# Moving two context loads ahead of the expert weights, and a GpSimd product behind a norm, in a two-layer gated decoder

## The chip, the cores and the metric

The kernel runs on one core of a Trainium2 chip. The core has TensorE (matmuls), VectorE, ScalarE, GpSimd and SyncE. Each engine works through its own list of instructions and waits for the others on semaphores. SyncE issues most transfers between main memory and the on-chip memory; GpSimd issues the indirect ones. In the profile they are PE, DVE, ACT, POOL and SP; SPq and POOLq are the queues from which SyncE and GpSimd issue. The metric is the time of one execution in microseconds (us), and of several runs the median.

## What is computed

The input x has 64 sequences of 128 tokens with 128 features; a context has 64 x 77 tokens of 128 features. Four residual blocks follow each other, each behind a layer norm and scaled by the tanh of a gate:

```
x = x + tanh(g_xattn[0]) * L0_xattn(layernorm(x), ctx, mask)   # relu projections, softmax, weighted sum of ctx
x = x + tanh(g_ffn[0])   * L0_ffn(layernorm(x))                # 8 experts, top 2, and a shared expert
x = x + tanh(g_xattn[1]) * L1_xattn(layernorm(x), ctx)         # decoder layer: self-attention on the diagonal,
                                                               # 8-head cross-attention, feed-forward; 3 inner norms
x = x + tanh(g_ffn[1])   * L1_ffn(layernorm(x))                # quantised linear, convolution over 3 tokens, linear
```

In the decoder layer the diagonal mask makes the self-attention a linear map. With y1, y2 and y3 for the three sums in it, the inner layers are n1 = norm(y1), n2 = norm(y2), n3 = norm(y3), each with a gain and a bias.

## The kernel before

All of x stays on the chip. The 64 sequences are worked on in 16 groups of four. The stages are: the first attention block; the expert block (routing and shared expert first, then 40 tiles of routed rows); the decoder layer; and the last block, which starts before the decoder layer has ended. Between the first two, and between the second and third, all engines meet (`end_phase`, L62), so the slowest engine sets the begin of the next stage. Each engine's order is written out by hand.

**First stage.** A pair of groups is one pass of a loop (`over_pairs`, L28). For each group SyncE loads x, the context (`ctxs`, for scores) and the mask (`load`). It loads the context a second time (`load_values`, into `ctxv`, two buffers), which TensorE multiplies with the probabilities into `psO` (`attend`, L544). VectorE then adds the result to x (`residual`, L683). A value load into a used buffer waits until the weighted sum of the group two before is done (`o_done`). In the last pass SyncE issues the value loads of groups 12 and 13, then all weights of the expert block (`load_experts_weights`, L144 to L159: the gate weights, then up weights, then down weights), and behind the loop the value loads of groups 14 and 15 (L458 to L459).

**Begin of the second stage.** SyncE issues the key and value weights of the decoder layer (L915) and the first contexts (L902). ScalarE splits the shared up weights into two parts (L1256), for which all up weights must have come. TensorE turns the key weights (L1057), then the first context (L1064), and computes the routing. GpSimd writes each row twice into a table in main memory with indirect transfers (`scatter`, L1418), eight for a group; this begins when the first group's rows have their places.

**Decoder layer.** The order is a software pipeline: in step k (`group(k)`), an engine works on several groups, so group k - 1 is in its first norms while group k - 3 is in its second and k - 4 in its third. A norm (`lean_moments`, L296 to L306) has VectorE compute means and variances with two tiny operations at its end, the negated mean (L305) and variance plus epsilon (L306). GpSimd (`lean_pool`, L313 and L315) raises to the power -1/2 and forms the shift; ScalarE (`lean_apply`, L322) applies both. Norm 0 is of x, norm 1 of y1, norm 2 of y2, norm 3 of y3. Beside these GpSimd fetches the routed rows of group k by eight indirect transfers (`fetch`, L2545, two at a time), sums the two rows of each token (`sum_routed`, L2553), and multiplies n1 and n2 with their gains (`residual1`, L2561, and `residual2`, L2568) and n3 in `last` (L2576, L2578). VectorE adds the summed rows to x at the end of its step (`add_routed`, L2663). Steps 0 to 15 fetch; `residual2` runs in steps 3 to 18, `norm(1, ...)` in steps 1 to 16, `last` from step 5 on.

Of the kernel before, what the change touches and what calls it, by code (L numbers as in the profile page):

```python
# [22 lines left out]
def later(g, n):  # L23

    return not isinstance(g, int) or g >= n


def over_pairs(eng, pairs, prepare, work, peeled=1):  # L28

    prepare(0)
    for p in range(peeled):
        work(p, p + 1)
    if peeled < pairs - 1:
        with eng.Fori(peeled, pairs - 1) as p:
            work(p, p + 1)
    work(pairs - 1, None)


def flamingo_gated(nc, x, ctx_tokens, mask, g_xattn, g_ffn, W, diagonal, gate_w, wg, wu, wd, swg, swu, swd,
# [31 lines left out]
    with top:  # L74
# [16 lines left out]

        weights_b = ExitStack()
        E, _, INTER = wg.shape
        SH = swg.shape[1]
        ST = -(-SH // P)
# [48 lines left out]
        def load_experts_weights(sp):  # L144
            sp.dma_start(gwn[:, :], gate_w).then_inc(router_loaded, 16)
            for k, (w, ws) in enumerate(((wg, swg), (wu, swu))):
                sp.dma_start(wsn[:, k, 0:SH], ws).then_inc(up_loaded, 16)
                for at, part in ((k * P, slice(0, P)), (V0 + k * RB, slice(P, INTER))):
                    n = part.stop - part.start
                    sp.dma_start(wel[:, :, at:at + n].bitcast(F32), w[:, :, part].rearrange("e h i -> h e i"))\  # L150
                      .then_inc(up_loaded, 16)
            full = SH // P
            sp.dma_start(dsn[:, 0:full, :], swd[0:full * P, :].rearrange("(j p) d -> p j d", p=P))\
              .then_inc(down_loaded, 16)
            sp.dma_start(dsn[0:SH - full * P, full, :], swd[full * P:SH, :]).then_inc(down_loaded, 16)
            sp.dma_start(d0l[:, :, :].bitcast(F32), wd[:, 0:P, :].rearrange("e i d -> i e d"))\
              .then_inc(down_loaded, 16)
            for at in (0, RB):
                sp.dma_start(d1n[at:at + R0, :, :], wd[:, P:INTER, :].rearrange("e i d -> i e d"))\  # L159
                  .then_inc(down_loaded, 16)  # L160
# [147 lines left out]
        def lean_pool(pool, g, slot, tiles, sems):  # L308

            _, _, vareps, rstd_t, shift_t, negmean = (t[:, slot] for t in tiles)  # L310
            _, _, moments, rstd, shift, _ = sems
            pool.wait_ge(moments, g + 1)
            pool.tensor_tensor(rstd_t, vareps, half_neg[:, :], ALU.pow).then_inc(rstd, 1)  # L313
            pool.wait_ge(rstd, g + 1)
            pool.tensor_tensor(shift_t, negmean, rstd_t, ALU.mult).then_inc(shift, 1)  # L315
# [22 lines left out]
        with ExitStack() as st:  # L338
# [74 lines left out]
            with nc.Block() as block:  # L413
                @block.sync
                def _(sp):
                    sp.dma_start(Wn[:, :], W).then_inc(w_loaded, 16)
                    sp.dma_start(diag[:, :], diagonal.rearrange("(h a) -> h a", a=1)).then_inc(w_loaded, 16)
                    sp.dma_start(graw[:, 0:2], g_xattn.partition_broadcast(P)).then_inc(gates_loaded, 16)
                    sp.dma_start(graw[:, 2:4], g_ffn.partition_broadcast(P)).then_inc(gates_loaded, 16)

                    def load(g, p, slot):
                        if later(g, 2):
                            sp.wait_ge(x_loaded[slot], 16 * p)
                            sp.wait_ge(cT_done, g - 1)
                            sp.wait_ge(mask_ready, g - 1)
                        b0 = g * GB
                        sp.dma_start(X[:, bass.ds(b0, GB), :], x[bass.ds(b0, GB), :, :].rearrange("b s d -> s b d"))\
                          .then_inc(x_loaded[slot], 16)
                        sp.dma_start(ctxs[:, slot, :, :],
                                     ctx_tokens[bass.ds(b0, GB), :, :].rearrange("b m d -> m b d"))\  # L430
                          .then_inc(ctx_loaded[slot], 16)
                        sp.dma_start(mski[:, slot, :].rearrange("p (b m) -> p b m", b=GB),
                                     mask[bass.ds(b0, GB), :].partition_broadcast(P)).then_inc(mask_loaded[slot], 16)

                    def load_values(g, p, slot):
                        if later(g, 2):
                            sp.wait_ge(ctxv_loaded[slot], 16 * p)
                            sp.wait_ge(o_done, g - 1)
                        sp.dma_start(ctxv[:, slot, :, :],
                                     ctx_tokens[bass.ds(g * GB, GB), :, :].rearrange("b m d -> m b d"))\  # L440
                          .then_inc(ctxv_loaded[slot], 16)

                    def prepare(p):
                        for slot in range(2):
                            load(slot, 0, slot)

                    def work(p, ahead):

                        for slot in range(2):
                            if not (isinstance(p, int) and p == 0):  # L450
                                load_values(2 * p - 2 + slot, p - 1, slot)
                            if ahead is not None:
                                load(2 * ahead + slot, ahead, slot)
                        if ahead is None:
                            load_experts_weights(sp)

                    over_pairs(sp, PAIRS, prepare, work, peeled=2)
                    for slot in range(2):  # L458
                        load_values(NG - 2 + slot, PAIRS - 1, slot)  # L459

                @block.gpsimd
                def _(pool):
# [247 lines left out]
        with ExitStack() as st:  # L710
# [181 lines left out]
            def on(g):  # L892

                return 0 <= g < NG
# [898 lines left out]
        with ExitStack() as st:  # L1793
# [192 lines left out]
            with nc.Block() as block:  # L1986
# [550 lines left out]
                def _(pool):  # L2537

                    def fetch(c, g, half):

                        if g >= 2:
                            pool.wait_ge(yr_ready, g - 1)
                            pool.wait_ge(xr_ready, g - 1)
                        for b in (2 * half, 2 * half + 1):
                            pool.indirect_dma_start(  # L2545
                                out=yr[:, g % 2, c, b, :], out_offset=None, in_=ys,
                                in_offset=bass.IndirectOffsetOnAxis(
                                    ap=homes[:, c, g * GB + b:g * GB + b + 1], axis=0)).then_inc(got[g % 2], 16)
# [31 lines left out]
                    def norm(i, g):  # L2580
                        lean_pool(pool, g, g % 2, lns[i], sems[i])

                    def group(k):
                        if k == 0:
                            constants()
                        if k == NG + 2:
                            pool.wait_ge(xr_ready, NG)
                            d_norm(0, 0)
                        if on(k - 1):
                            sum_routed(k - 1)  # L2590
                        if on(k):
                            fetch(0, k, 0)
                        if on(k - 1):
                            norm(0, k - 1)
                        if on(k - 5):
                            last(k - 5)
                        if k == 4:
                            pads()
                        if on(k):
                            fetch(1, k, 0)  # L2600
                        if on(k - 3):
                            norm(2, k - 3)
                        if k == NG + 2:
                            d_norm(1, 1)
                        if on(k):
                            fetch(0, k, 1)
                        if on(k - 3):
                            residual2(k - 3)
                        if on(k - 1):
                            norm(1, k - 1)  # L2610
                        if on(k):
                            fetch(1, k, 1)
                        if on(k - 4):
                            norm(3, k - 4)
                        if on(k - 1):
                            residual1(k - 1)

                    def constants():
                        pool.memset(pr[:, :, HM:HM + 1], 0.0).then_inc(pads_zeroed, 1)
                        pool.memset(ones[:, :], 1.0)  # L2620
                        pool.memset(ones_bf[:, :], 1.0)
                        pool.memset(big[:, :], BIG).then_inc(ones_ready, 1)
# [431 lines left out]
```

## Time and profile before

| | |
|---|---|
| runs | 1156.54, 1156.83, 1153.14 us; median 1156.54 |
| profiled execution | 1158.96 us, of which its span 1157.3 us |
| TensorE, matmuls | 989.0 us busy, 85% of the span |
| VectorE | 937.8 us, 81% |
| ScalarE | 766.5 us, 66% |
| GpSimd | 620.9 us, 54% |
| mean granted TensorE clock | 0.948 of full speed |

The span reaches from the first to the last instruction; the time of an execution is a little longer. Busy time counts work, not waiting; it averages over four stages that differ. In a timeline row the two numbers are start and duration in us, then come engine, line, operation and operands; the bracket gives how long the engine was idle before and what ended that.

### The profile page before, as it was taken

How to read it: one execution, taken by the hardware profiler on the slowest of the kernel's cores; microseconds unless marked ns; L12 is line 12 of the kernel's file. 1: busy time of each engine (PE TensorE's matmuls, PEld its weight loads, DVE VectorE, ACT ScalarE, POOL GpSimd, SP SyncE). 2: the span in 40 equal slices, each digit the busy share in tenths (PEclk: the TensorE clock that was granted, in tenths of full speed). 3: DMA queues.
4: the chain of work that ended last, by engine and by line, in shares of the span. 5: the costliest groups of instructions: out<-in, count | busy, mean ns of one | idle time of the engine just before them, and what ended most of it. 6: DMA issues, size and time to landing. Idle time of an engine off the chain costs nothing.

```text
span 1157.3 us, 22607 instructions
## 1 busy us (share of the span) xinstructions
PE 989.0 (85%) x6235; PEld 745.0 (64%) x6273; DVE 937.8 (81%) x3093; ACT 766.5 (66%) x1638; POOL 620.9 (54%) x718
## 2 busy tenths in 40 slices
PE   4886698888749999962799999999999988999997
PEld 3665576767537888851466666666666666777775
DVE  4996699888747888866889988998989867888885
ACT  3664687766537777732477777777777756777775
POOL 2220478787724444446578888888886353323220
PEclk9998799999969999985699999999999999999998
DMA  3546432323368888832122211222121000010000
GB/s 105 134 130 143 125 92 83 91 82 92 115 188 269 271 281 279 277 107 46 27 38 39 39 35 32 39 38 38 35 35 26 1 1 10 19 29 19 20 28 28
DMA packets 129716, 100.91 MB, mean 87 GB/s; under 512 B 64600, under 2 KB 107392, under 8 KB 129616
## 3 DMA queue, kind: packets, MB, share of 16 engines
q1 hardware_dynamic: 115664, 57.31, 18.9%
q0 software_dynamic: 13952, 42.42, 12.4%
q8 instruction: 44, 0.72, 0.3%
q14 instruction: 56, 0.46, 0.1%
HBM read 43.57 MB, written 30.56 MB: 64 GB/s over the span
## 4 chain that ended last, share of the span: by engine, by line
PE 23%; DVE 13%; POOL 8%; issue 7%; ACT 3%; DMA 1%; DVEq 0%; POOLq 0%; ACTq 0%
PE c_psS L2272 3%; PE c_psS L2273 3%; PE c_psS L2274 3%; POOL c_yr L2545 3%; PE c_bA L2175 3%; POOL c_ln_rstd L313 3%; DVE c_ln_stats L296 2%; PE c_psO L2119 2%; DVE c_mx L2736 2%; PE c_psS L2093 2%; POOL c_yr L2553 1%; ACT c_n L322 1%; DVE c_sc L2744 1%; PE c_bB L2144 1%; DVE d_hm L2957 1%
## 5 line engine op out<-in xcount | busy, mean ns | idle before, releaser
L2545 POOL DMA_INDIRECT c_yr<-routed_out,homes x128 | 134.7, 1052 | 40.8 <-issue 38.4
L1418 POOL DMA_INDIRECT routed_rows<-b_xnw,b_slots x128 | 125.0, 977 | 47.5 <-issue 36.1
L322 ACT ACTIVATE c_n<-c_y,c_ln_shift,c_ln_rstd 128x128 f32<-128x128 f32 x192 | 79.1, 488 | 35.8 <-POOL c_ln_shift L315 35.7
L1445 POOL TENSOR_TENSOR b_hl<-b_hf,b_hh 128x512 fp32r<-128x512 f32 x40 | 51.6, 1290 | 87.9 <-ACT b_hh L1350 87.9
L313 POOL TENSOR_TENSOR c_ln_rstd<-c_ln_vareps,half_neg 128x4 f32<-128x4 f32 x64 | 67.6, 1056 | 46.1 <-DVE c_ln_vareps L306 45.5
L2272 PE MATMUL c_psS<-d_wkh,d_xl 128*128 128x512 f32 x192 | 88.6, 461 | 0.7
L2632 POOL TENSOR_TENSOR lnD_rstd<-lnD_vareps,half_neg 128x4 f32<-128x4 f32 x16 | 16.2, 1014 | 121.6 <-DVE lnD_vareps L306 121.6
L2491 ACT ACTIVATE c_kbd<-c_kbd,d_big,d_hsc 128x512 f32<-128x512 f32 x64 | 52.0, 813 | 38.8 <-DVE d_hsc L2963 38.8
L2273 PE MATMUL c_psS<-d_wkl,d_xh 128*128 128x512 f32 x192 | 76.4, 398 | 0.0
L2274 PE MATMUL c_psS<-d_wkh,d_xh 128*128 128x512 f32 x192 | 76.2, 397 | 0.0
L2175 PE MATMUL c_bA<-c_l2T,c_hT 128*128 128x128 f32 x512 | 62.2, 275 | 4.2 <-issue 2.4
L2175 PEld LDWEIGHTS c_bA<-c_l2T,c_hT 128*128 128x128 f32 x512 | 61.1, 192 | 0.4
L2093 PE MATMUL c_psS<-c_kbd,c_qT 64*128 64x308 f32 x256 | 53.3, 494 | 7.9 <-DVE c_sc L2744 7.1
L2353 ACT ACTIVATE c_pT<-c_psP 103x384 f32<-103x384 f32 x128 | 55.1, 485 | 6.6 <-PE c_psP L2106 6.2
L2119 PE MATMUL c_psO<-c_pT,c_vp 103*64 103x128 f32 (+1 forms) x768 | 57.5, 286 | 0.2 <-ACT c_pT L2353 0.2
L2119 PEld LDWEIGHTS c_psO<-c_pT,c_vp 103*64 103x64 f32 (+1 forms) x768 | 41.7, 139 | 24.6 <-issue 21.0
L2106 PEld LDWEIGHTS c_psP<-ident,c_pr 128*103 128x103 f32 x384 | 47.6, 173 | 15.4 <-issue 9.1
L2106 PE MATMUL c_psP<-ident,c_pr 128*103 128x128 f32 x384 | 55.2, 281 | 0.0
L2736 DVE TENSOR_REDUCE c_mx<-c_psS 128x8 f32<-128x616 f32 x64 | 50.8, 793 | 4.4 <-PE c_psS L2093 4.4
L2753 DVE TENSOR_REDUCE c_sm<-c_pr 128x8 f32<-128x616 f32 x64 | 50.3, 786 | 4.9 <-ACT c_pr L2345 3.9
L2957 DVE TENSOR_REDUCE d_hm<-c_kbd 128x1 f32<-128x512 f32 x64 | 43.7, 683 | 12.9 <-ACT c_kbd L2484 12.1
L2744 DVE TENSOR_TENSOR c_sc<-c_psS,c_mx 128x616 f32<-128x616 f32 x64 | 50.9, 795 | 1.1
(395 smaller groups left out, 3264.6 us busy)
## 6 DMA issues: line engine op xcount, KB each, us to landing
b_wc<-b_we POOLq DMA_DIRECT2D x40, 624.0 KB, 4.0
b_xnw<-routed_rows SPq DMA_DIRECT2D x40, 258.0 KB, 4.0
routed_out<-b_yw SPq DMA_DIRECT2D x40, 256.0 KB, 2.6
X<-in_x SPq DMA_DIRECT2D x16, 256.0 KB, 3.1
out_x<-X SPq DMA_DIRECT2D x16, 256.0 KB, 2.3
ctxs<-in_ctx SPq DMA_DIRECT2D x16, 154.0 KB
mski<-in_mask_BxS_if SPq DMA_DIRECT2D x16, 154.0 KB, 4.3
ctxv<-in_ctx SPq DMA_DIRECT2D x16, 154.0 KB
```

The source lines that it names most:

```text
L313: pool.tensor_tensor(rstd_t, vareps, half_neg[:, :], ALU.pow).then_inc(rstd, 1)
L322: i = act.activation(dst(b), src(b), ACT.Identity, bias=shift_t[:, slot, b:b + 1], scale=rstd_t[:, slot, b:b + 1])
L1418: pool.indirect_dma_start(out=xs, out_offset=bass.IndirectOffsetOnAxis(ap=slots[:, c, g * GB + b:g * GB + b + 1], axis=0), in_=xnw[:, g % ...
L2093: i = pe.matmul(psS[:, k, 0:HB], qT[half, slot, b * P:(b + 1) * P], kbd[half, slot, b, k * HB:(k + 1) * HB], start=True, stop=True)
L2106: i = pe.transpose(psP[0:CH, k, c * P:(c + 1) * P], pr[:, b % 2, at_key:at_key + CH], ident[:, :])
L2119: i = pe.matmul(psO[k * DB:(k + 1) * DB, b * P:(b + 1) * P], vp[0:chunk[c], slot, b, k, c, :], pT[0:chunk[c], b % 2, k, c, :], start=(c == ...
L2175: i = pe.matmul(at(bA, b), hT[:, f, b * P:(b + 1) * P], l2T[:, f, :], start=False, stop=(b == GB - 1 and f == FT - 1))
L2272: pe.matmul(psH[b % 2][:, :], lo, wkh[:, k, :], start=False, stop=False)
L2273: pe.matmul(psH[b % 2][:, :], h, wkl[:, k, :], start=False, stop=False)
L2274: i = pe.matmul(psH[b % 2][:, :], h, wkh[:, k, :], start=False, stop=(k == TAPS - 1))
L2545: pool.indirect_dma_start(out=yr[:, g % 2, c, b, :], out_offset=None, in_=ys, in_offset=bass.IndirectOffsetOnAxis(ap=homes[:, c, g * GB + ...
L2736: v.tensor_reduce(mx[:, b % 2, :].rearrange("p (k h) -> p k h", k=2), s4, AX.X, ALU.max)\
```

## The change

In the first stage, SyncE issues the expert weights behind the value loads of the last two groups instead of ahead of them. In the decoder layer, GpSimd's step takes `norm(1, k - 1)` ahead of `residual2(k - 3)` instead of behind it. No instruction is added or removed.

```diff
                             if ahead is not None:
                                 load(2 * ahead + slot, ahead, slot)
-                        if ahead is None:
-                            load_experts_weights(sp)
 
                     over_pairs(sp, PAIRS, prepare, work, peeled=2)
                     for slot in range(2):
                         load_values(NG - 2 + slot, PAIRS - 1, slot)
+                    load_experts_weights(sp)
...
                         if on(k):
                             fetch(0, k, 1)
+                        if on(k - 1):
+                            norm(1, k - 1)
                         if on(k - 3):
                             residual2(k - 3)
-                        if on(k - 1):
-                            norm(1, k - 1)
                         if on(k):
                             fetch(1, k, 1)
```

## Rows read from the trace of the kernel before

**Rows 1.** Chain of waits, decoder layer: start, us, what; first and last of thirteen.

```profile
586.08 1.54 issue
...
871.55 1.56 issue
```

**Rows 2.** Timeline of SyncE's queue, end of the first stage and begin of the second.

```profile
89.91 0.35 SPq L145 DMA_DIRECT2D gwn<-in_L_ffn_gate_w  x1
...
100.04 2.39 SPq L159 DMA_DIRECT2D b_d1n<-in_L_ffn_wd  x2
102.53 1.65 SPq L439 DMA_DIRECT2D ctxv<-in_ctx  x2
116.97 0.83 SPq L915 DMA_DIRECT2D c_nat<-in_L_xattn_in_proj_w  x2
```

**Rows 3.** Timelines of TensorE, ScalarE and VectorE, the first stage's last groups.

```profile
99.55 1.10 PE L544 MATMUL a_psO<-ctxv,prT 77*128 77x128 f32 x8
...
106.24 0.18 ACT L606 ACTIVATION_READ_ACCUMULATOR pr<-sc,mx 128x1 f32 x1
...
109.23 2.05 PE L544 MATMUL a_psO<-ctxv,prT 77*128 77x128 f32 x8 [5.34 <-issue]
111.07 1.06 PE L534 MATMUL a_psP<-ident,pr 128*77 128x128 f32 x4
...
114.93 1.13 DVE L683 SCALAR_TENSOR_TENSOR X<-a_psO,rg,X 128x128 f32<-128x128 f32 x4 [2.14 <-PE a_psO L544]
```

**Rows 4.** Busy time by stretch: engines, granted clock, DMA share, GB/s.

```profile
108.00:111.00 3.00, 1.77 (x8) 1.80 (x9) 0.00 (x0) 0.00 (x0) 0.00 (x0) 0.50 0.03 8
```

**Rows 5.** Timelines of ScalarE, TensorE and GpSimd, begin of the second stage.

```profile
121.64 0.96 ACT L1256 ACTIVATE b_wsh<-b_wsn 128x256 fp32r<-128x256 f32 x3
...
125.11 0.75 PE L1064 MATMUL b_psT<-ident,b_yw 77*128 77x77 f32 x4 [1.78 <-DVE b_xl L1470]
...
135.02 1.23 POOL L1418 DMA_INDIRECT routed_rows<-b_xnw,b_slots  x1 [10.78 <-DVE b_slots L1524]
```

**Rows 6.** Waits of GpSimd, 135 to 345 us: total us, times, longest.

```profile
POOL routed_rows L1418 <- issue: 36.1, 125, 0.3
```

**Rows 7.** Timeline of GpSimd, decoder step nine.

```profile
718.02 1.04 POOL L313 TENSOR_TENSOR c_ln_rstd<-c_ln_vareps,half_neg 128x4 f32<-128x4 f32 x1 [0.93 <-DVE c_ln_vareps L306]
...
722.09 1.03 POOL L2545 DMA_INDIRECT c_yr<-routed_out,homes  x1 [0.15 <-issue]
...
727.55 0.96 POOL L2545 DMA_INDIRECT c_yr<-routed_out,homes  x1 [0.30 <-issue]
728.53 1.28 POOL L2568 TENSOR_TENSOR c_r<-c_n,c_rows 128x512 f32<-128x512 f32 x1
729.99 1.04 POOL L313 TENSOR_TENSOR c_ln_rstd<-c_ln_vareps,half_neg 128x4 f32<-128x4 f32 x1 [0.19 <-DVE c_ln_vareps L306]
731.12 0.19 POOL L315 TENSOR_TENSOR c_ln_shift<-c_ln_negmean,c_ln_rstd 128x4 f32<-128x4 f32 x1
731.83 1.03 POOL L2545 DMA_INDIRECT c_yr<-routed_out,homes  x1 [0.51 <-issue]
```

**Rows 8.** VectorE: line 305 over the span (ns min/median/max), then step nine's timeline.

```profile
L305 DVE TENSOR_SCALAR c_ln_negmean<-c_ln_mv x64: 169/194/1694, 528.9 to 951.6; 128x4 f32<-128x4 f32 x64
...
728.16 1.69 DVE L305 TENSOR_SCALAR c_ln_negmean<-c_ln_mv 128x4 f32<-128x4 f32 x1
...
738.09 0.69 DVE L2663 TENSOR_TENSOR X<-X,c_yr 128x512 f32<-128x512 f32 x1 [1.16 <-POOL c_yr L2553]
```

**Rows 9.** Timeline of GpSimd and VectorE, decoder step four.

```profile
609.21 1.27 POOL L2568 TENSOR_TENSOR c_r<-c_n,c_rows 128x512 f32<-128x512 f32 x1
609.46 1.06 DVE L305 TENSOR_SCALAR c_ln_negmean<-c_ln_mv 128x4 f32<-128x4 f32 x1
...
617.38 1.28 DVE L2763 COPY c_iv<-c_iv 128x128 f32<-128x128 f32 x1
```

**Rows 10.** Busy time by stretch: PE, PEld, DVE, ACT, POOL, clock, DMA share, GB/s.

```profile
750.00:774.00 24.00, 21.87 (x164) 15.53 (x164) 21.53 (x67) 17.32 (x38) 19.69 (x21) 1.00 0.20 36
```

## The prediction

> **What bounds the kernel now.** I read the page first, then one view for each edit. The page gives no single bound: TensorE is busy 85% of the span, VectorE 81%, GpSimd 54%. These are means over unlike stages, so each edit is priced in its own stage.
>
> For the decoder layer I read the chain of waits. In thirteen steps running it holds a piece of up to 1.56 us in which VectorE waits for nothing that the profile shows; the first and the last stand in [rows 1] (in one step it is booked on L306 instead), and between them a step takes (871.55 - 586.08) / 12 = 23.8 us. GpSimd's and VectorE's timelines tell the rest, read at step nine, whose first norm is at 718.02. In it GpSimd stands still for 0.93 us before the first norm [rows 7], and VectorE 1.16 us before it may add the routed rows, waiting for GpSimd [rows 8]. So the step goes round through GpSimd: norm, fetches, norm, fetches, product, norm, fetches, norm, products, and a short trip through VectorE. VectorE's tiny operation at L305 takes 0.17 us at its quickest and 1.69 us here. It ends when the product of `residual2` (728.53 to 729.80) has ended [rows 7, 8]. The product thus delays the input of the norm that is queued behind it on GpSimd.
>
> For the first stage I read SyncE's timeline, then TensorE's, VectorE's and ScalarE's. SyncE issues the expert weights from 89.91 to 102.43, and only then the last two value loads [rows 2]. TensorE stands 5.34 us before the values of group 14 [rows 3]. The stage ends with VectorE's residual at 114.93 + 1.13 = 116.06, and the next one begins at 116.97 [rows 2, 3].
>
> **First edit: the loads of groups 14 and 15 ahead of the weights.** Nothing is added or removed; two issues pass the weights (12 issues, from the gate weights to the last down part).
> 1. The load of group 14 waits for the weighted sum of group 12, that of group 15 for the sum of group 13, whose matmuls end at 99.55 + 1.10 = 100.65 [rows 3]. SyncE waits at the second of these, and the weights are queued behind it: they start near 101.1 instead of 89.9.
> 2. The 5.34 us of TensorE go. What is late next is ScalarE's exponentials of group 15, which end at 106.24 + 0.18 = 106.42 [rows 3]. From the last transposes to the end of the residual the trace has 116.06 - 111.07 = 5.0 us, at the lower clock (1.2 GHz: the same eight matmuls take 2.05 us at 109.23 and 1.10 at 99.55), so compute ends by 111.5, or near 110 at the higher one. The value load of group 15, issued at 100.7, is not needed before about 107.7; those of groups 14 and 15 were issued at 102.53 and all transfers were over by 108 [rows 2, 4], although the weights were in front.
> 3. SyncE needs 102.43 - 89.91 = 12.5 us to issue the weights, as the queue accepts them [rows 2]. Starting at 101.1 it ends at 113.6. The end of the stage joins all engines, so SyncE now ends it, not compute. With the 0.9 us from 116.06 to 116.97, the next stage begins at 114.6, **2.3 us** earlier. Bounds: if SyncE were as quick as with its shortest rows here (0.35 us, 12 x 0.35 = 4.2), compute would bind at 111.5 and the gain would be 116.06 - 111.5 = 4.6, or 6 us with the tail at the higher clock; if issuing took 2.3 us longer, nothing.
> 4. The second stage starts with weights still under way. Before, the last weight had been issued at 102.43 and the queue was empty by 108, under 5.6 us later; after, that is at or before 119.2. The up weights are needed 121.64 - 116.97 = 4.7 us into the stage, so at 119.3, the key weights after them, the contexts 8.1 us in (122.7) [rows 2, 5]. The key weights and contexts are issued only at the stage's start, behind the weights. I price this at 0 to 2 us and take 0: the up weights stand well in front of the last ones.
> 5. From the first scatter at 135.02, GpSimd waits through that stage only for its own issue gaps (36.1 us in 125) [rows 5, 6]. It sets the stage, so an earlier start is kept to the end.
>
> **Second edit: `norm(1, k - 1)` ahead of `residual2(k - 3)` on GpSimd.** The same instructions run. The norm's wait for VectorE now has the product, two fetches, the norm of `y3`, the product of `residual1` and the sum of routed rows queued behind it.
> 1. Before, from the product's start to the next fetch: 731.83 - 728.53 = 3.30 us [rows 7]. It holds the product (1.28), a wait of 0.19, the norm, and a gap of 0.51 in front of the fetch.
> 2. After: without the product in its way, VectorE's pair, two operations of 0.17 us, is done by 728.16 + 0.34 = 728.50, and GpSimd is free at 727.55 + 0.96 = 728.51 [rows 7, 8]. The norm starts there; its two operations take 731.12 - 729.99 = 1.13 us to the start of the second, then 0.19, the product's 1.28, and 0.15 to the fetch, as the one at 722.09 has behind another large product [rows 7]. Sum 2.75: 0.55 us less; with a little more between the operations I take **0.5**.
> 3. What is late next: the sum of routed rows and VectorE's trip behind it, both earlier by the same amount. VectorE's other idle 1.16 us and a TensorE busy 21.87 us of 24 [rows 8, 10] leave room for it. ScalarE gets its norm 1.4 us earlier, off this round. The product's reader, `third_sum`, comes a group later.
> 4. The hold shows 13 times, in steps 3 to 15. In step 4 the hold is 1.06 us because VectorE comes later: its pair would be done near 609.46 + 0.34 = 609.80, while GpSimd is free at 609.2 [rows 9]. The norm would wait 0.6 us there, 0.6 + 2.75 = 3.35 against 3.30, and the step gains nothing. In steps 16 to 18 there are no fetches and the round is open; I take 0. Sum: 12 x 0.5 = **6.0 us**. Bounds: 13 x 0.55 = 7.2; below, a loss of 13 x 0.15 = 2 if every step went as step 4 with 0.1 us more between the operations.
>
> **Sum.** 2.3 + 6.0 = 8.3 us. The profiled execution took 1158.96 us (span 1157.3) and would take 1150.7; it is 2.4 us above the median of the runs. Against the median: 1156.54 - 8.3 = **1148.2 us**.
>
> **Rivals.**
> - *Issuing is not what ends the stage*: SyncE's 12.5 us come from a queue already full of loads, and after the change the queue is empty. Then 6.0 + 6.0 = 12 us: 1144.5. Against it: at 89.91 little was under way either, and only the first issues were quick before the queue pushed back. Chance 0.12.
> - *Weights too late*: the second stage waits for the key weights or contexts for the 2.3 us that it won. Only the decoder gains: 1150.5. Chance 0.13.
> - *The hold moves on*: the product, now later, meets another VectorE operation. In step 4 the copy at L2763 took 1.28 us because it met the sum of routed rows [rows 9]; ordinarily it starts just ahead of that sum. If this happens in each of the 12 steps and costs half the gain, 2.3 + 3.0: 1151.2. Chance 0.13. The Trainium skill (SBUF — State Buffer, Who interferes with whom) says that VectorE and GpSimd share a pair of ports under an exclusive lock, and that the order of issue decides who is blocked; by that rule reordering moves a collision and doesn't remove it, and the nearest pair is that of the norm of `y3`. The trace agrees that something is held for the whole product (1.69 against 0.17 us [rows 8]); whether it finds a victim on the path isn't in it.
> - *The decoder's step is set elsewhere*, and only the 2.3 us remain: 1154.2. For it: VectorE and TensorE are both busy nine tenths of a step [rows 10]; against it: VectorE stands 1.16 us each step, and TensorE over 2 us of 24. Chance 0.11.
> - *Slower*: the norm, now first, waits for VectorE on an idle GpSimd while the product that filled this time stands behind it. From a wait of 0.5 us on the step loses; step 4 would show 0.6. If VectorE came 1.2 us after GpSimd in all 13 steps, 13 x 0.7 = 9.1 lost, 2.3 won: 1163.3. Against it: in step nine, the steady case, the two arrive together (728.50 and 728.51). Chance 0.06.
> - *It doesn't do what it says*: the two loads still come late, as the value loads wait for the sums of groups 12 and 13, and GpSimd's reorder is absorbed: 1156.5. Chance 0.05.
>
> **How the numbers follow.** The forecast has 0.40, with 1146.5 to 1151 as its own range. 1144.0 to 1155.0 takes in all but the last two and the tail of the first rival. A difference of 0.3% (3.5 us, so below 1153.1) is about what a measurement tells from no change. Faster: forecast 0.40, the three rivals with 1144.5, 1150.5 and 1151.2, together 0.38, less 0.04 for their weak ends: 0.74. Same: the fourth rival, the last and those weak ends, 0.20. Slower: 0.06.
>
> **What would show it.** SyncE: the two value loads at about 95.8 and 100.7, weights from 101.1 to 113.6, the second stage from 114.6, the first scatter near 132.7. TensorE: no gap of 5 us before the sums of group 14. Decoder: L305 back to about 0.2 us for the norm of `y1`, a hold of 0.5 to 0.9 us at the norm of `y3` instead, the gap from product to fetch 0.15, steps half a microsecond shorter. Wrong if the second stage begins later than 116, if the first scatter is more than 135.02 - 116.97 = 18.05 us behind its begin, or if the steps stay as long as they are.

## Result, and the profile after

The changed kernel took 1143.95 us (median of six runs, 1142.90 to 1148.74), the kernel before in the same series 1155.38 us: ratio 0.9913, 95% interval 0.9890 to 0.9936. A second series gave 1143.47 us and 0.9899 (0.9880 to 0.9918). By the ratios that is 10 to 11.7 us; 8.3 were forecast. The two profiled executions are further apart, 1158.96 and 1144.22 us (spans 1157.3 and 1142.5). Part of these 14.7 us is chance, as the experiments show.

First stage. SyncE's queue, where [rows 2] was (start and duration in us, line, operands):

```profile
89.09 11.77 SPq L439 DMA_DIRECT2D ctxv<-in_ctx  x4
100.90 0.37 SPq L145 DMA_DIRECT2D gwn<-in_L_ffn_gate_w  x1
...
108.73 1.40 SPq L159 DMA_DIRECT2D b_d1n<-in_L_ffn_wd  x2
111.39 0.83 SPq L914 DMA_DIRECT2D c_nat<-in_L_xattn_in_proj_w  x2
```

The value loads stand in front, the last of the four issued by 100.86. The weights start at 100.90, where 101.1 was forecast, but end at 110.13 instead of 113.6: 9.2 us for the twelve issues, not 12.5. TensorE and VectorE, where [rows 3] was:

```profile
103.56 1.10 PE L543 MATMUL a_psO<-ctxv,prT 77*128 77x128 f32 x8
106.31 0.66 PE L533 MATMUL a_psP<-ident,pr 128*77 128x128 f32 x4 [1.65 <-ACT pr L605]
107.66 1.64 PE L543 MATMUL a_psO<-ctxv,prT 77*128 77x128 f32 x8 [0.68 <-ACT prT L613]
```

```profile
109.34 1.13 DVE L682 SCALAR_TENSOR_TENSOR X<-a_psO,rg,X 128x128 f32<-128x128 f32 x4 [2.60 <-PE a_psO L543]
```

The sums of group 14 begin without a wait. What is late next is ScalarE's exponentials (1.65 us), as forecast. VectorE ends at 110.47, 0.34 us behind SyncE: the two nearly tie, and the next stage begins 0.92 us later. The clock falls to its lower level during the last sums (1.64 us, between the 1.10 at 2.4 GHz and the 2.05 at 1.2 GHz of [rows 3]): the granted clock is 1.00 of full speed from 105 to 108 us, in which TensorE is busy for 1.00 us, and 0.53 in the next three. The first scatter, where [rows 5] was:

```profile
128.65 1.23 POOL L1417 DMA_INDIRECT routed_rows<-b_xnw,b_slots  x1 [9.99 <-DVE b_slots L1523]
```

It comes 17.26 us behind the stage's begin (18.05 before), so late weights cost nothing in this execution.

Decoder layer, step nine on GpSimd, where [rows 7] was (in brackets the idle time before, and what ended it):

```profile
717.36 0.95 POOL L2544 DMA_INDIRECT c_yr<-routed_out,homes  x1 [0.31 <-issue]
718.40 1.05 POOL L313 TENSOR_TENSOR c_ln_rstd<-c_ln_vareps,half_neg 128x4 f32<-128x4 f32 x1
719.53 0.19 POOL L315 TENSOR_TENSOR c_ln_shift<-c_ln_negmean,c_ln_rstd 128x4 f32<-128x4 f32 x1
719.68 1.26 POOL L2567 TENSOR_TENSOR c_r<-c_n,c_rows 128x512 f32<-128x512 f32 x1
721.11 1.03 POOL L2544 DMA_INDIRECT c_yr<-routed_out,homes  x1 [0.17 <-issue]
```

From the norm's start to the next fetch it is 721.11 - 718.40 = 2.71 us (2.75 forecast), where 3.30 stood. VectorE's line 305 over the span, then in this step, where [rows 8] was:

```profile
L305 DVE TENSOR_SCALAR c_ln_negmean<-c_ln_mv x64: 169/200/1097, 522.5 to 936.6; 128x4 f32<-128x4 f32 x64
```

```profile
717.96 0.35 DVE L305 TENSOR_SCALAR c_ln_negmean<-c_ln_mv 128x4 f32<-128x4 f32 x1
...
720.12 0.85 DVE L305 TENSOR_SCALAR c_ln_negmean<-c_ln_mv 128x4 f32<-128x4 f32 x1
```

The operation for the norm of y1 takes 0.35 us instead of 1.69. Even this is a hold, by the fetch: it began 0.6 us into the fetch and ends with it (717.36 + 0.95 = 718.31), and so it does in eleven steps, within 0.02 us. It costs little: the norm starts 0.09 us behind that fetch, the norm of y3 0.02 behind its own. In [rows 8] the operation began at 728.16, inside a fetch as well, and with its 0.17 us would have ended ahead of the product's start at 728.53; so the fetch held it first, and then the product. The product now holds the operation for the norm of y3, for 0.85, until the product's end (719.68 + 1.26 = 720.94): the hold of 0.5 to 0.9 us that was forecast. It costs nothing, as GpSimd reaches that norm only at 723.41.

From the first fetch to the last sum of routed rows the layer took 880.31 - 512.45 = 367.9 us before and 865.35 - 505.95 = 359.4 us after. Four rows of GpSimd account for this: idle time by cause (total us, times, longest), and line 315 (busy us, mean ns | idle). Before:

```profile
POOL c_yr L2545 <- issue: 38.4, 113, 0.8
POOL c_ln_rstd L313 <- DVE c_ln_vareps L306: 28.0, 30, 4.0
POOL c_yr L2553 <- DMA c_yr<-routed_out,homes: 4.3, 4, 1.9
```

```profile
L315 POOL TENSOR_TENSOR c_ln_shift<-c_ln_negmean,c_ln_rstd 128x4 f32<-128x4 f32 x55 | 12.5, 228 | 4.6
```

After:

```profile
POOL c_yr L2544 <- issue: 33.8, 112, 0.8
POOL c_ln_rstd L313 <- DVE c_ln_vareps L306: 27.0, 19, 4.0
POOL c_yr L2552 <- DMA c_yr<-routed_out,homes: 3.4, 4, 1.6
```

```profile
L315 POOL TENSOR_TENSOR c_ln_shift<-c_ln_negmean,c_ln_rstd 128x4 f32<-128x4 f32 x55 | 10.9, 199 | 4.6
```

This is where the time came from: 4.6 us from the gaps in front of fetches, 1.0 from waits for VectorE (eleven fewer), 0.9 from landing rows, 1.6 from a tiny operation that got shorter. That is 8.1 of 8.5 us. The split between the second and the third is chance. Over four traces of each order on GpSimd the waits for VectorE are 27.7 to 28.5 us before and 25.6 to 27.0 after, so nearer 2 us less, while the wait for landing rows is 3.7 to 4.4 and 3.4 to 4.2 us. The whole stretch is 367.3 to 368.1 us in the four with the old order and 358.8 to 359.8 in the four with the new one.

Busy time in step ten, where [rows 10] was (TensorE, weight loads, VectorE, ScalarE, GpSimd, clock, DMA share, GB/s):

```profile
725.93:749.36 23.43, 22.16 (x172) 15.77 (x168) 21.03 (x67) 17.55 (x39) 19.51 (x23) 1.00 0.20 37
```

TensorE has 1.3 us left in this step; in the 24 us of [rows 10], which are not exactly a step, it had 2.1.

### The profile page after: what moved, and what is told of

It reads as the page before. It is cut to its first block, busy times and chain, and to the rows that moved or that the text cites. A ratio compares the mean times of both kernels' runs of the same rounds, so it can differ in the third digit from the quotient of the medians.

```text
span 1142.5 us, 22645 instructions
## 1 busy us (share of the span) xinstructions
PE 989.0 (87%) x6273; PEld 744.3 (65%) x6273; DVE 926.9 (81%) x3093; ACT 764.9 (67%) x1638; POOL 618.2 (54%) x718
## 4 chain that ended last, share of the span: by engine, by line
PE 23%; DVE 13%; POOL 10%; issue 6%; ACT 3%; DMA 0%; DVEq 0%; POOLq 0%; ACTq 0%
POOL c_yr L2544 3%; POOL c_ln_rstd L313 3%; PE c_psS L2271 3%; PE c_psS L2272 3%; PE c_psS L2273 3%; PE c_bA L2174 2%; DVE c_ln_stats L296 2%; DVE c_mx L2735 2%; PE c_psS L2092 2%; PE c_psO L2118 2%; POOL c_yr L2552 1%; POOL c_r L2567 1%; DVE c_sc L2743 1%; PE c_psS L2268 1%; DVE d_hm L2956 1%
## 5 line engine op out<-in xcount | busy, mean ns | idle before, releaser
L2544 POOL DMA_INDIRECT c_yr<-routed_out,homes x128 | 134.3, 1049 | 36.3 <-issue 33.8
```

Source lines behind the costliest of these rows:

```text
L2544: pool.indirect_dma_start(out=yr[:, g % 2, c, b, :], out_offset=None, in_=ys, in_offset=bass.IndirectOffsetOnAxis(ap=homes[:, c, g * GB + ...
```

## Experiments

**The two edits apart.** The first edit alone leaves GpSimd's order as it was, the second alone SyncE's.

```diff
 first edit alone:
-                        if ahead is None:
-                            load_experts_weights(sp)
...
+                    load_experts_weights(sp)
 second edit alone:
+                        if on(k - 1):
+                            norm(1, k - 1)
                         if on(k - 3):
                             residual2(k - 3)
-                        if on(k - 1):
-                            norm(1, k - 1)
```

> Only the first edit: the value loads of groups 14 and 15 ahead of the expert weights, GpSimd's decoder order as before. Theory: the two edits add up, and this one is worth what stands in the trace of the changed kernel up to the first fetch, 512.45 - 505.9 = 6.5 us: ratio to the kernel before 0.9944, the second stage from about 111.4, the decoder's steps 23.9 us long as before. Rival, the price in the prediction: 2.3 us, ratio 0.998. Rival, a later stage takes some of it back (GpSimd's scatters or the decoder's begin set by something else): first fetch earlier by 6.5 us but the end by less than 5.

> Only the second edit: norm of y1 ahead of the product on GpSimd, loads and weights as before. Theory: the decoder's steps 5 to 15 are 0.67 us shorter each, as in the changed kernel, 8.4 us from the first fetch to the last sum of routed rows: ratio 0.9928. Rival, the price in the prediction: 12 x 0.5 = 6.0 us, ratio 0.9948. Rival, part of the 8.4 us came from the earlier begin (clock or phase): under 7 us here, and the sum of the two single edits is then short of the 14.9 us that both have together in the traces.

First edit alone: 0.9974 (0.9958 to 0.9989), 3.0 us; steps of 23.87 us. Second edit alone: 0.9941 (0.9926 to 0.9955), 6.8 us; steps of 23.19 us, 358.9 us from the first fetch to the last sum. 3.0 + 6.8 = 9.8 us: within the intervals the edits add up to the whole. The theory of 6.5 us for the first edit falls; the second edit shows its 8.4 us or more in the trace with the old first stage, so its gain doesn't hang on the earlier begin. The timed 6.8 us are less than the 8.9 us of that trace, but their interval reaches from 5.2 to 8.5 us; timing alone can't tell the prediction's 6.0 from 8.4. The second edit's own trace shows why the first theory fell. Its loads are as before, and yet its first stage isn't:

```profile
89.45 0.35 SPq L145 DMA_DIRECT2D gwn<-in_L_ffn_gate_w  x1
...
99.31 1.35 SPq L159 DMA_DIRECT2D b_d1n<-in_L_ffn_wd  x2
100.77 0.95 SPq L439 DMA_DIRECT2D ctxv<-in_ctx  x2
113.41 0.83 SPq L915 DMA_DIRECT2D c_nat<-in_L_xattn_in_proj_w  x2
```

```profile
106.55 1.17 PE L544 MATMUL a_psO<-ctxv,prT 77*128 77x128 f32 x8 [3.10 <-issue]
```

The weights took 11.2 us, TensorE waited 3.10 us for the values and not 5.34, and the stage began 3.6 us earlier than in [rows 2]. Of these, 2.2 us are the wait, 0.9 the sums of group 14 (1.17 us, against 2.05 in [rows 3], where TensorE stood idle from 105 to 108 us and its granted clock was 0.57 of full speed in that time; here it was busy for 1.45 us of it, at 0.92), and 0.5 were there before this point.

**How much the first stage varies.** The kernel before was profiled twice more, the changed kernel once more; there is no edit in these.

> The kernel before, profiled a second time, for its first stage: two traces with its order of loads have TensorE waiting 5.34 and 3.10 us for the values of group 14 and the second stage beginning at 116.97 and 113.41. Theory: this wait is the part that varies, as SyncE's weight issues in front of the value loads take 12.5 or 11.2 us; a third draw has a wait between 2.5 and 5.5 us, and the stage begins as much later. Rival: 5.34 is the rule and 3.10 the exception: 5.2 to 5.5 again, begin near 117 (or 118 where the first transfers come 1.1 us later, as in some runs). The decoder's steps stay at 23.86 us.

> The kernel before, profiled a third time, with the same two theories as the second: a wait for the values of group 14 somewhere between 2.5 and 5.5 us, or always near 5.3.

> The changed kernel once more, as a second draw of both stages beside the three variants of this series. Theory: executions of one kernel differ most in the first stage. The kernel with only GpSimd's order changed has the first stage of the kernel before, yet its second stage began at 113.41 and not at 116.97, as TensorE's wait for the values of group 14 was 3.10 instead of 5.34 us. With no such wait the changed kernel's first stage should vary less: second stage from 111 to 113.5, steps of 23.2 us as in the first trace, ratio to the kernel before 0.990 to 0.993. Rival: the 6.4 us that the two first traces show for the first stage are its real gain: the ratio is 0.9871 (14.9 of 1157).

TensorE before the sums of group 14, in the second and the third trace of the kernel before:

```profile
107.33 1.43 PE L544 MATMUL a_psO<-ctxv,prT 77*128 77x128 f32 x8 [3.64 <-issue]
```

```profile
106.57 1.33 PE L544 MATMUL a_psO<-ctxv,prT 77*128 77x128 f32 x8 [3.21 <-issue]
```

Both waits lie inside the theory's 2.5 to 5.5 us, and neither in the rival's 5.2 to 5.5. With the other kernels of this study there are four executions with the weights in front and eight with the value loads in front. As the whole stage is 1.1 us later in some of them, the begin of the second stage is counted from SyncE's issue of group 15's x:

| order of loads | weight issues, us | wait for the values of group 14 | from the x load to the second stage |
|---|---|---|---|
| weights first (four) | 12.5, 11.2, 11.4, 11.1 | 5.34, 3.10, 3.64, 3.21 | 29.8, 26.7, 27.5, 27.0 |
| values first (eight, without the kernel of the next experiment) | 9.2 to 9.9 | none | 24.2 to 25.3 |

The means are 27.7 and 24.7: 3.0 us, the same as the timed runs gave for the first edit alone. The execution from which the prediction was worked out is the longest of the four, by 2.3 us. From 90 to 93 us its DMA moved 117 GB/s, that of the other three 151 to 189; why stays open. With the values first, SyncE ended last in three of the eight (by 0.2 to 0.4 us) and VectorE in five (by 0.3 to 1.1 us). The changed kernel's second trace begins its second stage at 111.54 and has steps of 23.18 us; its ratio of 0.9899 (0.9880 to 0.9918) fits the theory's 0.990 to 0.993 and not the 0.9871 of the rival.

The eight traces also show that weights can come late. In two of them TensorE, about to turn the key weights, waits for transfers that SyncE issued behind the expert weights, 0.44 us in the third variant of the last experiment (shown here) and 0.31 us in the fourth:

```profile
118.06 0.69 PE L1056 MATMUL b_psB<-ident,c_nat 128*128 128x128 f32 x2 [0.44 <-DMA c_cols<-in_L_xattn_in_proj_b]
```

Their first scatters come 17.77 and 17.89 us behind the stage's begin. Over all eight that distance is 16.9 to 17.9 us, with the weights first 17.3 to 18.1, so this cost is lost in the spread.

**What sets the pace of the weight issues.**

```diff
                         load_values(NG - 2 + slot, PAIRS - 1, slot)
+                    sp.dma_start(w1n[:, :, :], ...)     # 256 KB each,
+                    sp.dma_start(w2n[:, :, :] ..., w2)  # from load_layer1_weights
+                    sp.dma_start(cbn[:, :], ...)
                     load_experts_weights(sp)
```

> The changed kernel, with three loads of 256 KB each (two weights and the bias rows of the last block, needed only there) issued just ahead of the expert weights instead of in the second stage. Theory: SyncE's 12.5 us before were the bytes that stood in its queue ahead of the weights (872 KB before, 154 KB after, 718 KB at the 224 GB/s of that stretch are 3.2 us). With 768 KB more ahead the 12 weight issues should take 12.5 us or more instead of 9.2, SyncE should end near 114.5 to 115, and the second stage should begin 3 to 4 us later than in the changed kernel, set by SyncE and not by VectorE's residual. Rival: the issuing pace is a matter of the weights' own shape, so that they take 9.2 us again and only the issue times of the three loads come on top: SyncE ends near 111 to 112, the stage begins 0 to 1.5 us later. Second question, the rival of weights that come too late: if the second stage waits for them, ScalarE's first split of the up weights comes more than 4.7 us behind the stage's begin.

1145.67 us, ratio 0.9918 (0.9904 to 0.9932). SyncE's queue, and ScalarE's first split of the up weights:

```profile
104.06 0.32 SPq L145 DMA_DIRECT2D gwn<-in_L_ffn_gate_w  x1
...
113.83 1.43 SPq L159 DMA_DIRECT2D b_d1n<-in_L_ffn_wd  x2
116.30 0.83 SPq L914 DMA_DIRECT2D c_nat<-in_L_xattn_in_proj_w  x2
```

```profile
120.97 0.96 ACT L1255 ACTIVATE b_wsh<-b_wsn 128x256 fp32r<-128x256 f32 x3
```

The weights took 115.26 - 104.06 = 11.2 us, as with the old order in three of four executions, against 9.2 to 9.9 with nothing but one value load ahead. So the pace goes with what stands ahead in the queue, as far as one trace with more ahead can show it; the 12.5 us or more that the theory worked out were not reached, so its arithmetic (bytes over 224 GB/s) is not borne out in size. VectorE's residual was done at 111.69 + 1.13 = 112.82, and the stage waited for SyncE until 116.30. This is the end of the stage that the prediction had expected, and here it did come. The split follows 4.67 us behind the begin, as before (121.64 - 116.97 [rows 2, 5]): the up weights are not late. The first scatter, 17.75 us behind the begin, isn't either, though the last weights were issued 1.0 us ahead of the stage. The interval of the whole time overlaps with the changed kernel's. From the first scatter to the first fetch this kernel took 375.5 us, against 375.4 to 378.5 in the others; whether the three loads that are gone from the second stage helped there can't be told from this spread.

**The gap in front of a fetch, or the hold.**

```diff
                         if on(k - 1):
                             norm(1, k - 1)
-                        if on(k - 3):
-                            residual2(k - 3)
                         if on(k):
                             fetch(1, k, 1)
+                        if on(k - 3):
+                            residual2(k - 3)
```

> The changed kernel with the product of residual2 one place later still, behind the next two fetches and just ahead of the norm of y3. Theory of the gap: of the 0.67 us per step most comes from the gap in front of a fetch, 0.51 us behind a small operation and 0.16 behind a large one; here a fetch follows the norm's small operation again, so GpSimd's idle time before fetches goes from 33.8 us back to about 38.4, and steps 5 to 15 are 0.3 to 0.4 us longer than in the changed kernel, some 4 to 4.5 us in all (23.55 instead of 23.2 us a step). Rival, the theory of the prediction's first paragraph, the hold: what counts is only that the product no longer stands between VectorE's pair and the norm of y1; here it doesn't either, so the time is that of the changed kernel, within 1 us.

1149.03 us, ratio 0.9950 (0.9932 to 0.9967), steps of 23.51 us. GpSimd in a step, and its idle time:

```profile
722.08 0.19 POOL L315 TENSOR_TENSOR c_ln_shift<-c_ln_negmean,c_ln_rstd 128x4 f32<-128x4 f32 x1
722.79 1.01 POOL L2544 DMA_INDIRECT c_yr<-routed_out,homes  x1 [0.51 <-issue]
```

```profile
POOL c_yr L2544 <- issue: 38.4, 113, 0.8
```

The theory of the gap holds: the fetch stands behind a tiny operation again, the gap is 0.51 us, the total is back at 38.4, and a step is 0.33 us longer than in the changed kernel. Of the 0.68 us that the change gives a step, half is thus the gap; the other half stays here (23.86 to 23.51), and is the wait of 0.19 us [rows 7] and the tiny operation at L315. Before the change this one met VectorE's `add_x`, as in step nine (the 1.6 us of line 315 above are some eleven steps of 0.15):

```profile
734.87 0.68 DVE L2799 TENSOR_TENSOR X<-X,c_o 128x512 f32<-128x512 f32 x1
```

```profile
735.26 0.34 POOL L315 TENSOR_TENSOR c_ln_shift<-c_ln_negmean,c_ln_rstd 128x4 f32<-128x4 f32 x1
```

The tiny operation ends 0.05 us behind the end of `add_x` and takes 0.34 us instead of 0.19. The Trainium skill (SBUF — State Buffer, Who interferes with whom) says that a VectorE operation with both inputs in SBUF, as this addition has, contends with a GpSimd operation that reads SBUF. The trace agrees (0.34 against 0.19 us). In the changed kernel `add_x` runs from 723.80 to 724.48 and L315 from 724.55 on, for 0.19 us, so they no longer meet.

**More of the same: what binds next.** Four variants of the changed kernel's step on GpSimd. First, `last` parted, its addition in front of the next fetch:

```diff
                         if on(k - 3):
                             norm(2, k - 3)
+                        if on(k - 5):
+                            last_add(k - 5)     # second operation of last
```

> The changed kernel, with the two operations of the last norm's gain and bias on GpSimd parted: the product stays behind the norm of x, the addition goes behind the norm of y2, right in front of the next fetch. Theory of the gap: a fetch behind a norm's small operation starts 0.51 us after it, behind a large one 0.16; the addition now stands in front of that fetch, and the product in front of the other, so each of steps 5 to 15 should be 0.35 us shorter: 11 x 0.35 = 3.9 us, ratio to the kernel before 0.3 points lower than the changed kernel's, GpSimd's idle time before fetches 33.8 - 3.9 = 29.9 us. Rival, the order only moves holds: the addition, now beside the two tiny operations of the norm of y1 or the norm of y3 on VectorE, delays them by as much, and the time stays within 1 us of the changed kernel's.

1145.01 us, ratio 0.9909 (0.9891 to 0.9927): no gain, and steps of 23.34 us, 0.16 longer. The gaps fell as expected, from 33.8 to 29.8 us. But GpSimd now comes to the norm of y2 before VectorE:

```profile
716.80 1.04 POOL L313 TENSOR_TENSOR c_ln_rstd<-c_ln_vareps,half_neg 128x4 f32<-128x4 f32 x1 [0.71 <-DVE c_ln_vareps L306]
```

```profile
POOL c_ln_rstd L313 <- DVE c_ln_vareps L306: 34.9, 30, 4.0
```

Neither theory said this: a wait took the gap's place, and it is larger than the gap. (The operation for the norm of y3 is held longer, 1.04 us for 0.85, but off GpSimd's way.) With the addition gone from its way to the norm of y2, GpSimd gets there 1.35 us sooner, and VectorE had been only 0.7 us ahead of it. In the changed kernel VectorE's pair for that norm ends at 736.68 and GpSimd takes it up at 737.37:

```profile
736.52 0.16 DVE L306 TENSOR_SCALAR c_ln_vareps<-c_ln_mv 128x4 f32<-128x4 f32 x1
```

```profile
737.37 1.06 POOL L313 TENSOR_TENSOR c_ln_rstd<-c_ln_vareps,half_neg 128x4 f32<-128x4 f32 x1
```

Second, a fetch into the wait ahead of the norm of x:

```diff
                         if on(k):
                             fetch(0, k, 0)
+                            fetch(1, k, 0, 0)   # first half of the pair below
...
-                            fetch(1, k, 0)
+                            fetch(1, k, 0, 1)   # second half
```

> The changed kernel, with the third of a step's eight fetches moved into the 0.92 us that GpSimd stands still ahead of the norm of x. Nothing is added. Theory: a fetch with its gap takes 0.30 + 0.95 = 1.25 us; in the hole it delays the norm by 1.25 - 0.92 = 0.33 us, or up to 0.55 if the fetch holds VectorE's tiny operations until it ends, and at its old place it is gone: 0.7 to 0.9 us less a step for steps 1 to 15, some 10 to 13 us in all, ratio to the kernel before 0.979 to 0.983. Rival: the round through GpSimd is then no longer what sets the step, as TensorE is busy 21.9 of 23.2 us and VectorE 20.8: the gain stops at 0.3 us a step, 4 us.

1143.62 us, ratio 0.9901 (0.9882 to 0.9919), steps of 23.03 us: the rival's side, 0.15 us a step instead of 0.7 to 0.9. The wait of 0.92 us is gone, and two others stand in its place:

```profile
715.28 1.03 POOL L313 TENSOR_TENSOR c_ln_rstd<-c_ln_vareps,half_neg 128x4 f32<-128x4 f32 x1 [0.28 <-DVE c_ln_vareps L306]
...
719.98 1.04 POOL L313 TENSOR_TENSOR c_ln_rstd<-c_ln_vareps,half_neg 128x4 f32<-128x4 f32 x1 [0.60 <-DVE c_ln_vareps L306]
```

From the sum's end (705.74) to the norm of y1 VectorE now has the longer way. Only what stands behind that norm is still GpSimd's alone. So third, the product out of that part, into the wait ahead of the norm of x:

```diff
+                        if on(k - 4):
+                            residual2(k - 4)
                         if on(k - 1):
                             norm(0, k - 1)
...
-                        if on(k - 3):
-                            residual2(k - 3)
```

> The changed kernel, with the product of residual2 taken a step later, in the 0.92 us that GpSimd stands still ahead of the norm of x. Theory: on GpSimd's round the step loses the product (1.26) and gets a 0.51 gap in front of the fetch instead of 0.16, so 0.9 us less; but the product (1.28) is longer than the hole and would run across VectorE's two tiny operations of the norm of x (they come about 0.6 us behind the second fetch's end), which are held until it ends, so that the norm starts about 0.6 us later. Net 0.3 us a step shorter, 3 to 4 us in all. If the tiny operations are not held: 0.5 a step, 6 us. Rival, the product's reader comes too early: third_sum waits for it and the step gets longer.

1140.56 us, ratio 0.9880 (0.9852 to 0.9907). In the trace most steps take 22.8 to 23.0 us, three of the eleven 23.2 to 24.1, and from the first fetch to the last sum it is 356.5 us: 3 us less than in the changed kernel, as worked out, of which steps five to fifteen give 2.1. VectorE and GpSimd at the norm of x:

```profile
776.38 0.54 DVE L305 TENSOR_SCALAR c_ln_negmean<-c_ln_mv 128x4 f32<-128x4 f32 x1
```

```profile
775.60 1.28 POOL L2567 TENSOR_TENSOR c_r<-c_n,c_rows 128x512 f32<-128x512 f32 x1
777.07 1.05 POOL L313 TENSOR_TENSOR c_ln_rstd<-c_ln_vareps,half_neg 128x4 f32<-128x4 f32 x1 [0.19 <-DVE c_ln_vareps L306]
```

The tiny operation is held until the product's end (776.88), and the norm starts 0.19 us after it. That is 1.49 us behind the fetch's end, where the changed kernel has 0.92: 0.57 us later, and about 0.6 had been expected. Fourth, both moves, with the product behind `last`:

```diff
                         if on(k - 5):
                             last(k - 5)
+                        if on(k - 4):
+                            residual2(k - 4)
...
-                        if on(k - 3):
-                            residual2(k - 3)
```

> The changed kernel with the third fetch of a step in the 0.92 us ahead of the norm of x, and the product of residual2 a step later, behind the two operations of last. Theory: with the third fetch moved alone GpSimd waits 0.28 us for VectorE ahead of the norm of y2 and 0.60 ahead of the norm of y1, and the step is 23.03 us. The product (1.27) now fills these two waits and delays the norm of y1 by about 0.45 us; behind that norm GpSimd loses the product and gets the 0.51 us gap for the 0.16, 1.07 us less: 23.03 + 0.45 - 1.07 = 22.4 us a step, about 0.75 less than in the changed kernel, 8 us in all, ratio to the kernel before near 0.984. Rival: TensorE, busy 21.8 us a step, or the landing of the last fetches ahead of their sum sets the step from here on: 22.8 us as with the product moved alone, ratio 0.988.

1143.70 us, ratio 0.9879 (0.9857 to 0.9901); 357.5 us from the first fetch to the last sum. Steps are 22.5 to 22.9 us, four of them 23.0 to 23.6: the rival's side. The waits for VectorE are all but gone, and the sum waits for its rows instead, 7 times in place of 4:

```profile
POOL c_yr L2552 <- DMA c_yr<-routed_out,homes: 7.3, 7, 2.3
```

```profile
POOL c_ln_rstd L313 <- DVE c_ln_vareps L306: 16.3, 6, 5.2
```

Whether TensorE, busy 21.8 us of a step, has a share in this isn't settled. The third variant has the lowest median, but the intervals of all these ratios overlap.

## Why the prediction was right, and where it was wrong

The direction and both mechanisms held: the two loads came in time, and the norm no longer waited for the product. The time was 1143.95 where 1148.2 stood, just below 1144.0, the lower end of the wide range. But the kernel before took 1155.38 in that series and not 1156.54; by the ratios the two series give 1146.5 and 1144.9. The 1143.95 is near the 1144.5 of the first rival, but not by its sum of 6.0 and 6.0, where the traces give 3.0 and 8.5.

- *First edit, steps 1 and 2* held: weights from 100.90, no wait of TensorE, ScalarE late next.
- *First edit, step 3* failed. The 12.5 us of issuing were carried over as if they belonged to the weights. They belong to what stands ahead in the queue: 9.2 to 9.9 us after the move, 11.2 with other loads put ahead. So SyncE doesn't end the stage alone but ties with VectorE. The first rival had this mechanism, at a chance of 0.12.
- *The begin it was counted from* was off too: 116.97, in an execution with an unusually long wait. The prediction saw that this execution was 2.4 us above the median, and used that for the sum alone, not as a sign that a row of it, the 5.34 us, might be unusual. Against the mean of four executions the first edit is worth 3.0 us, near the 2.3 of the sum. By luck two errors nearly cancelled; the rival's 6.0 us was wrong in size although its mechanism held.
- *First edit, step 4* held in the main, at 0 of its 0 to 2 us: no wait for late weights in the first trace, 0.31 and 0.44 us in two others. *Step 5* held: of the earlier begin nothing was given back that can be told from the spread of a few us between traces.
- *Second edit, steps 1 and 2* held but for the size. The wait of 0.19 us and the gap, 0.17 instead of 0.51, are most of what was gained at that place, 0.59 us in step nine. What the 0.5 left out is the 0.15 us at L315, and the allowance "a little more between the operations" wasn't needed. Steps five to fifteen took (880.31 - 617.32) - (865.35 - 609.81) = 7.45 us less, 0.68 each. In the prediction's reading the hold is the reason, though most of its 0.55 is the gap (0.36); by the experiment that put the product later still, the gap is half of the 0.68.
- *Second edit, step 4* was a little low for step four, which gained 0.2 us (23.57 to 23.35 us; 23.57 to 23.66 and 23.03 to 23.35 over four traces of each order). For step three it took 0.5 us; in the first two traces that step gained nothing (23.05 and 23.06), and over all of them it varies too much to tell.
- *The rival in which the hold moves on* got its place right in part: it does, to the norm of y3, where it finds no victim. The Trainium skill's rule of an exclusive lock (SBUF — State Buffer, Who interferes with whom) agrees with three rows, 1.69 [rows 8], 0.85 and 0.54 us, each ending within 0.05 us of the product's end; in the last two the product had started first. What a hold costs is read from the time at which GpSimd needs the result.
- *"Decoder's step is set elsewhere"* was wrong for this change, but it is true one step further: with the addition of `last` out of GpSimd's way to the norm of y2, GpSimd waits there for VectorE (0.71 us).

So the miss of 2 to 3 us is, by the traces, the decoder's term, 6.0 where 7.5 to 8.5 came, and some 0.7 us of the first stage.

## What to carry to other kernels

Here the duration of an issue belonged to the queue's state, not to the instruction; when an issue is moved, ask what will stand ahead of it at the new place. Before a wait of one profiled execution is made a term of a sum, see whether it is one that varies; where only one trace is there, a time above the median is a warning. In a loop in which two engines hand work to each other, moving work from one side gains only until the other side is late, and here that point was 0.7 us away, at the norm of y2.

## What the runs showed of the hardware

The gap in front of an indirect transfer on GpSimd is 0.50 to 0.52 us behind a tiny operation and 0.14 to 0.18 behind a large one for nearly all fetches of every kernel here, with a few exceptions in each. It moved with the order of operations, and between the changed kernel and the one with the product later still it made 4.6 us of idle time. Why it differs isn't settled; no run here took it apart. In the changed kernel, VectorE's operation of 0.17 us lasted 0.32 to 0.36 us in eleven steps in which it began 0.6 us into such a transfer on GpSimd, until that ended. With one order of loads, the weight issues took 11.1 to 12.5 us and the wait for two loads 3.1 to 5.3 us, from one execution to the next.
